# Feed-forward passes spread over the whole tile, and query products of two steps in one instruction

### Which function is being tuned?

```python
x = x + 0.5 * ffn(layernorm(x))
x = x + cell(layernorm(x))
x = x + 0.5 * ffn(layernorm(x))

def ffn(x):      # 64 experts of 64 hidden units, the 8 best weighted, the others by zero
    aff = x @ centroids.T
    idx = top_k(aff + expert_biases, 8)
    w = sigmoid(aff[idx]); w = w / (sum(w) + 1e-8)          # into cw at idx
    h = silu(einsum('td,edf->etf', x, W_up))
    y = einsum('etf,efd->etd', h, W_down)
    return silu(x @ Ws_up) @ Ws_down + einsum('etd,te->td', y, cw)

def cell(x):     # 8 heads, state S is 32 x 32 for each head and sequence
    xp = silu(x @ W_in.T); k, v, q, beta = ...              # four projections
    def step(S):
        kn = k / (norm(k) + 1e-6)
        S = tanh(beta * S + outer(v - S @ kn, kn))
        Sq = S @ q
        return S, Sq * silu(Sq)
    return scan(step) @ W_out.T                             # over 1,024 tokens
```

### Which lines change?

The passes follow each other without a gap: in the steady tiles a pass begins at step 44 of the tile before and has one gate in every second, even step. The silu of a chunk stands two steps ahead of its gate, thus in an even step too. TensorE's up-projections have two buffers in place of four, and the first two are placed ahead of the first gate. `times_q` is called in odd steps only, for two steps in one instruction. The routing of both tiles of a pass is merged (seven of its thirteen VectorE operations become one for both), and its slots move to steps 11 to 39; the copies X1P, X2P and BT are dropped for double buffers, the scaling of BN goes from VectorE to ScalarE, the cell's silu and output product are split into halves, keys are stored and loaded ahead of queries.

```diff
+FIRST_GATE, GATE_EVERY = 44, 2
+def gate_at(p, e):
+    if p == 0 or p == LAST_TILE_PASS:
+        return p * STEPS + 2 + e
+    if p == 1:
+        return STEPS + 2 + e * 41 // EC
+    if p == TILES and e >= BEFORE_TURN:
+        return TILES * STEPS + e - BEFORE_TURN
+    if p == TILES + 1:
+        return TILES * STEPS + 31 + e
+    return (p - 1) * STEPS + FIRST_GATE + GATE_EVERY * e
+def silu_at(p, e):
+    slow = p != 1 and p != TILES + 1 and not (p == TILES and e >= BEFORE_TURN)
+    return gate_at(p, e) - (2 if slow else 1)
+def deep(p):
+    return 4 if p in (0, LAST_TILE_PASS) else 2
...
             def times_q(j, t):
...
-                dve.wait_ge(s_done, n_of(j, t, 1) + 2)
-                dve.tensor_tensor(PQ[:, t // HALF, :, t % HALF, :].rearrange("p n g -> p g n"), SR[:, t % RING, :, 0:N], QB[:, t, :, :], ALU.mult).then_inc(pq_done, 1)
+                dve.wait_ge(s_done, n_of(j, t + 1, 1) + 2)
+                dve.tensor_tensor(PQ[:, t // HALF, :, t % HALF:t % HALF + 2, :].rearrange("p n t g -> p (t g) n"),
+                                  SR[:, t % RING:t % RING + 2, :, 0:N].rearrange("p t g n -> p (t g) n"),
+                                  QB[:, t:t + 2, :, :].rearrange("p t g n -> p (t g) n"), ALU.mult).then_inc(pq_done, 2)
...
             def background(k, slot):
+                for p in (k, k + 1):
+                    if ffns(p):
                         for e in range(EC):
+                            if 2 * gate_at(p, e) == 2 * STEPS * k + slot:
+                                gate(p, e)
...
-                    before = (j, t - 1) if t else (j - 1, STEPS - 1)
+                    before = (j, t - 3) if t > 1 else (j - 1, STEPS - 2)
...
                         outer(j, t, 1)
-                        if there(before[0]):
+                        if t % 2 == 1 and there(before[0]):
                             times_q(*before)
                         add(j, t, 1)
```

More of the change, by code:

```diff
@@ L27 @@
 QUARTERS = 4
[L28 to L66, removed]
@@ L69, in route_slots @@
-def route_slots(k):
[L71 to L78, removed]
+BUFS = 4
+FIRST_GATE, GATE_EVERY = 44, 2
+BEFORE_TURN = (STEPS - FIRST_GATE) // GATE_EVERY
+SHARED_UP, SHARED_SILU, SHARED_DOWN = 10, 14, 18
+LAST_TILE_PASS = TILES + 2
+def gate_at(p, e):
[8 more added lines that the diff above has]
+    return (p - 1) * STEPS + FIRST_GATE + GATE_EVERY * e
@@ new lines, in silu_at, with first_up_at, shared_at @@
+def silu_at(p, e):
+    slow = p != 1 and p != TILES + 1 and not (p == TILES and e >= BEFORE_TURN)
+    return gate_at(p, e) - (2 if slow else 1)
+def first_up_at(p, e):
+    if p in (0, 1, LAST_TILE_PASS):
+        return p * STEPS
+    if p == TILES + 1:
+        return gate_at(p, 0) - 2
+    return gate_at(p, 0) - 4 + 2 * e
+def deep(p):
+    return 4 if p in (0, LAST_TILE_PASS) else 2
+def shared_at(p):
+    if p == 0:
+        return 0, (60, 62, 64)
+    if p == TILES + 1:
+        return TILES, (70, 74, 78)
+    return p, (SHARED_UP, SHARED_SILU, SHARED_DOWN)
@@ new lines, in output_at @@
+def output_at(p):
+    if p == TILES:
+        return TILES, 45
+    if p == TILES + 1:
+        return TILES, 2 * STEPS - 1
+    return p, OUT_AT if p < TILES + 2 else 2 * STEPS - 1
+STATS, AGGR, EPS = (22, 38), (23, 39), 40
+XN, BIASED, MAX, REPLACE, CHOSEN, PICKED = (43, 46), 54, (55, 58), (59, 62), 63, 66
+TOTAL, SCALED, INVERSE, WEIGHTS = 67, 70, 71, (74, 75)
+ROUTE_DVE = (STATS, AGGR, EPS, XN, BIASED, MAX, REPLACE, CHOSEN, PICKED, TOTAL, SCALED, INVERSE, WEIGHTS)
+ROUTE_PE, ROUTE_ACT = (46, 47, 75), (47, 50, 78)
@@ new lines @@
+SECOND_HALF_SUMS, FIRST_HALF_SUMS = (4, 7, 11, 15, 19, 23), (68, 71, 75, 79, 83, 87)
+LAST_SUMS = (98, 100, 102, 104, 106, 108, 110, 112)
+CELL_SILU, CELL_PRODUCT, CELL_MATMUL, CELL_SUM = (90, 26), (98, 30), 31, 34
+X1_AT, OUT_AT = 86, 87
+INPUTS_DVE = (88, 89, 90, 94, 102, 105, 106, 107)
+INPUTS_PE = (94, 95, 97)
+INPUTS_ACT = (95, 97, 101, 103, 110, 114, 118, 122)
+PLACE_V = {GRP * r + GRP - 5 + 2 * b: (r + 1, b) for r in range(NGRP - 1) for b in range(B)}
+GD, GT, GA = 11, 3, 3
+PD, PP, PT, PA = 8, 2, 4, 8
@@ L143, in macaron_program @@
         VN = sb("VN", [P, 2, B, STEPS])
-        BN = sb("BN", [P, 2, B, STEPS])
-        BT = sb("BT", [P, 2, B, STEPS])
+        BN = [sb(f"BN{i}", [P, 2, B, STEPS]) for i in range(2)]
+        HB = sb("HB", [P, 2])
+        MID = sb("MID", [P, 1])
         KB = sb("KB", [P, STEPS, G, W1])
@@ L201, in there, with ffns, us_of @@
             return not isinstance(j, int) or 0 <= j < TILES
-        def ffns(k):
-            return [u for u, j in ((0, k), (1, k - 3)) if there(j)]
+        def ffns(p):
+            return [u for u, j in ((0, p), (1, p - 3)) if there(j)]
+        def us_of(p):
+            us = ffns(p)
+            return us, slice(us[0], us[-1] + 1), slice(P * us[0], P * us[-1] + P)
         def g_of(h):
@@ L281, in _, with route, cell_inputs @@
             pool.wait_ge(pool_consts, 3)
-            def route(u, j):
-                pool.wait_ge(gd[u], j * GD + 3)
-                pool.tensor_tensor(rstd[u][:], ve[u][:], POW[:, 0:1], ALU.pow).then_inc(gp[u], 1)
+            def route(p):
+                both = us_of(p)[1]
+                pool.wait_ge(gd, p * GD + 1)
+                pool.tensor_tensor(RSTD[:, both], VE[:, both], POW[:, both], ALU.pow).then_inc(gp, 1)
+            def cell_inputs(k):
+                pool.wait_ge(pd, k * PD + 3)
+                pool.tensor_tensor(RSTD[:, 2:3], VE[:, 2:3], POW[:, 2:3], ALU.pow).then_inc(pp, 1)
+                pool.wait_ge(pd, k * PD + 5)
+                pool.tensor_tensor(KSS[:, 1, :], KSS[:, 0, :], POW[:, 8:16], ALU.pow).then_inc(pp, 1)
             def iteration(k):
-                if there(k - 2):
-                    route(1, k - 2)
+                if k > 0 and ffns(k + 1):
+                    route(k + 1)
                 if there(k):
[L291 to L299, removed]
+                    cell_inputs(k)
+                if k == 0:
+                    route(1)
+            route(0)
             each_iteration(iteration)
@@ L337, in down @@
[L337 to L341, removed]
+                    pe.wait_ge(ga, p * GA + 1)
+                    for u in us:
+                        ins = pe.matmul(gate_ps[:, 256 + E * u:256 + E * u + E], XT[p % 2][:, u, :], CENT[:], start=True, stop=True)
+                else:
+                    pe.wait_ge(gd, p * GD + 11)
+                    for u in us:
+                        ins = pe.transpose(gate_ps[:, P * u:P * u + P], cw[u][:], IDENT[:])
@@ new lines, in route, with up @@
+                ins.then_inc(gt, 1)
+            def up(p, e):
+                us, both, cols = us_of(p)
+                if e == 0:
+                    pe.wait_ge(ga, (p + 1) * GA)
+                    if p == LAST_TILE_PASS:
+                        pe.wait_ge(pd, TILES * PD)
+                        pe.wait_ge(pa, TILES * PA)
+                if deep(p) == 2:
+                    pe.wait_ge(gated, p * EC + e - 1)
+                elif e >= deep(p) or p > 0:
+                    pe.wait_ge(gated, p * EC + max(0, e - deep(p) + 1))
+                if p == 0 and e % (EC // QUARTERS) == 0:
+                    pe.wait_ge(experts_in[e * QUARTERS // EC], 32)
+                to = up_ps[e % deep(p)]
+                pe.matmul(to[:, cols], WU[:, e, :, :], XT[p % 2][:, both, :], start=True, stop=True)
+                pe.matmul(to[:, 256 + cols.start:256 + cols.stop], SEL[:, 2 * e:2 * e + 2, :],
+                          CT[p % 2][:, both, :], start=True, stop=True).then_inc(up_done, 1)
@@ L342, in down, with shared_up @@
+            def shared_up(p):
+                us, both, cols = us_of(p)
+                if p == 0:
+                    pe.wait_ge(weights_in, 16 * 8)
+                pe.matmul(shared_ps[:, cols], WSU[:], XT[p % 2][:, both, :], start=True, stop=True).then_inc(shared_up_done, 1)
+            def down(p, e):
+                pe.wait_ge(gated, p * EC + e + 1)
+                if e == 0:
                     pe.matmul(acc_ps[:, 0:2 * D], IDENT[:], ZERO[:], start=True, stop=False)
+                us = ffns(p)
@@ L343, in down, with shared_down @@
                 for u in us:
-                    if e < EC:
-                        pe.wait_ge(gated, 2 * (k * EC + e) + 2)
-                        ins = pe.matmul(acc[u], HG[:, e % DEEP, u, :], WD[:, e, :], start=False, stop=False)
-                    else:
-                        ins = pe.matmul(acc[u], HSH[:, u, :], WSD[:], start=False, stop=(u == us[-1]))
+                    ins = pe.matmul(acc[u], HG[:, e % BUFS, u, :], WD[:, e, :], start=False, stop=(e == EC - 1 and u == us[-1]))
                 ins.then_inc(down_done, 1)
+            def shared_down(p):
+                pe.wait_ge(shared_silu_done, p + 1)
+                for u in ffns(p):
+                    pe.matmul(acc[u], HSH[:, u, :], WSD[:], start=False, stop=False)
@@ L370, in row_sums @@
                     pe.wait_ge(pq_done, j * STEPS + first + steps)
```

(230 more changed lines are left out.)

362 lines of the change are left out of this document (111 added, 251 removed).

### What does the profiler show before the change?

One profiled execution on the slowest core, in us unless ns is written; L12 is line 12 of the kernel. 1 busy time (PEld: TensorE's weight loads), 2 busy tenths in 40 slices (PEclk: granted clock), 3 DMA queues, 4 the chain that ended last, 5 costly groups with the idle time before them and its releaser, 6 DMA issues.

```text
span 1737.7 us, 41039 instructions
## 1 busy us (share of the span) xinstructions
PE 1202.6 (69%) x7100; PEld 1026.3 (59%) x7100; DVE 1591.5 (92%) x14616; ACT 1532.7 (88%) x7142; POOL 57.5 (3%) x72
## 2 busy tenths in 40 slices
PE   6574748677684967758497684858768485876486
PEld 5464737575563756647375663647656374765385
DVE  4599999999999999999999999999999999998984
ACT  3599999989998999999999999999999999998982
POOL 0000000000000000000000000000000000000000
PEclk9677769889696988969799796979979697897797
DMA  5715335090622609063270805418081441807200
GB/s 120 166 38 128 79 84 123 10 198 4 143 63 62 146 7 199 4 131 77 52 157 5 189 16 113 95 32 177 5 173 32 102 106 24 184 3 162 44 2 4
DMA packets 78838, 150.38 MB, mean 87 GB/s; under 512 B 53040, under 2 KB 62192, under 8 KB 62192
## 3 DMA queue, kind: packets, MB, share of 16 engines
q1 hardware_dynamic: 78576, 147.77, 39.1%
HBM read 142.41 MB, written 5.31 MB: 85 GB/s over the span
## 4 chain that ended last, share of the span: by engine, by line
DVE 43%; PE 21%; ACT 14%; issue 13%; DMA 5%; POOL 2%; SPq 2%; POOLq 0%; DVEq 0%; ACTq 0%
DVE PR L728 10%; DVE UU L740 8%; DVE WT L734 7%; DVE HG L673 6%; PE cell_ps L372 5%; DVE DEL L728 4%; ACT HS L472 4%; DVE PQ L748 4%; PE acc_ps L346 4%; ACT QS L531 3%; PE up L331 3%; PE up L332 3%; ACT qs_ps L531 3%; ACT SR L538 2%; DMA QB<-query_rows 2%
## 5 line engine op out<-in xcount | busy, mean ns | idle before, releaser
L728 DVE CUSTOM_DVE_ANT_0 PR<-SR,KB 128x33 f32<-128x33 f32 x4096 | 618.5, 189 | 49.7 <-ACT SR L538 37.5
L538 ACT ACTIVATE SR<-UU 128x64 f32<-128x64 f32 x2048 | 516.1, 252 | 87.6 <-DVE UU L740 59.7
L531 ACT ACTIVATE qs_ps<-SR,BT 128x32 f32<-128x32 f32 x2016 | 568.1, 282 | 11.3
L531 ACT ACTIVATE QS<-SR,BT 128x32 f32<-128x32 f32 x2016 | 523.9, 308 | 0.0
L346 PE MATMUL acc_ps<-WD,HG 128*128 128x128 f32 x2048 | 363.1, 293 | 151.9 <-DVE HG L673 148.5
L734 DVE TENSOR_TENSOR WT<-KB,DEL 128x64 f32<-128x64 f32 x2048 | 445.9, 218 | 11.9 <-issue 0.2
L346 PEld LDWEIGHTS acc_ps<-WD,HG 128*128 128x128 f32 x2048 | 285.6, 194 | 232.6 <-DVE HG L673 228.3
L748 DVE TENSOR_TENSOR PQ<-SR,QB 128x128 f32<-128x128 f32 x1024 | 383.6, 375 | 12.1 <-DMA QB<-query_rows 11.7
L728 DVE DVE_READ_ACCUMULATOR2_ANT DEL<- 128x1 f32 x4096 | 340.1, 83 | 0.8 <-issue 0.2
L372 PE MATMUL cell_ps<-PQ,IDENT 128*128 128x128 f32 (+1 forms) x2048 | 280.9, 278 | 0.0
L372 PEld LDWEIGHTS cell_ps<-PQ,IDENT 128*128 128x128 f32 x2048 | 267.8, 193 | 15.9 <-issue 5.3
(11 more groups left out here) (114 smaller groups left out, 1263.7 us busy)
## 6 DMA issues: line engine op xcount, KB each, us to landing
KB<-key_rows SPq DMA_DIRECT2D x256, 264.0 KB, 14.2
QB<-query_rows SPq DMA_DIRECT2D x256, 256.0 KB, 17.1
key_rows<-KT SPq DMA_DIRECT2D x64, 33.0 KB, 2.2
WU<-in_w_up SPq DMA_DIRECT2D x4, 512.0 KB, 6.7
WD<-in_w_down SPq DMA_DIRECT2D x4, 512.0 KB, 7.3
query_rows<-QT SPq DMA_DIRECT2D x64, 32.0 KB, 2.0
XA<-in_x SPq DMA_DIRECT2D x32, 32.0 KB, 2.1
out_y<-OT SPq DMA_DIRECT2D x32, 32.0 KB, 1.9
```

The costliest lines, as they stand in the source:

```text
L531: ins = act.activation(QS[h][:, hh, :], SR[:, (t - 1) % RING, g, 0:N], ACT.Identity, scale=beta[:, hh, h, t:t + 1])
L538: act.activation(SR[:, t % RING, g_of(h), 0:N], UU[:, g_of(h), :], ACT.Tanh).then_inc(s_done, 1)
L728: ins = dve.tensor_tensor_reduce(PR[:, g, :], SR[:, (t - 1) % RING, g, :], KB[:, t, g, :], 1.0, 0.0, ALU.mult, ALU.add, DEL[:, g:g + 1])
```

### How fast was the old version?

| | before |
|---|---|
| time, median of 3 runs | 1739.16 us (1738.69 to 1741.22) |
| profiled execution | 1739.72 us, span 1737.7 us |
| VectorE (DVE) busy | 1591.5 us, 92% |
| ScalarE (ACT) busy | 1532.7 us, 88% |
| TensorE (PE) busy | 1202.6 us, 69% |
| the pattern of transfers in the stretches repeats (one tile) | about every 102 us |
| gate, 128 columns / 256 columns, mean duration | 284 ns / 416 ns |
| VectorE's first product of a step waits for ScalarE's state | 37.5 us, 51 waits, longest 2.6 us |
| VectorE waits for the power of KSS (GpSimd), the squares KSQ (ScalarE), QB (DMA) | 9.1, 7.1, 11.7 us |
| granted clock of TensorE, 635 to 660, 660 to 685, 685 to 710 us | 0.56, 0.83, 1.00 of full speed |

### Faster or slower?

The edit cost 1.8% of the run time.

| | before | after |
|---|---|---|
| time, median | 1739.61 us (4 runs, 1738.69 to 1741.22) | 1771.21 us (4 runs, 1768.99 to 1772.91) |
| ratio, 95% interval | | 1.018 (1.0162 to 1.0198), 1.8% slower |
| profiled execution, span | 1737.7 us | 1767.2 us (run of 1768.99 us) |
| VectorE busy | 1591.5 us, 92% | 1643.7 us, 93% |
| granted clock of TensorE, 660 to 760 us | 0.86 of full speed | 0.93 of full speed |

The last two lines are worked out from the starts of the first product PR of each of the 1,024 steps in the trace; tiles are counted from 1. A bare step has no background work but gate and silu; its length is the median of the steps at the same place of tiles 4 to 14. Of the 29.5 us of span, 26.3 lie between the first step and the last; start and end of the kernel are 1.8 and 1.4 us longer.

A forecast was written before the change was run, and what follows sets the result against it. The VectorE-ScalarE chain of the cell's steps was taken to bound the kernel. Pairs 6.5 us a tile dearer against 7 us of savings gave net 0.5 us, 9 us over 16 tiles: 1730 us, range 1685 to 1772.

The forecast's parts named there:

- taking the product out of the even step only uncovers ScalarE's silu: Pairs of steps, VectorE and ScalarE: a pair becomes 3.08 us, a tile 98.6 us, 6.5 us more than before.
- The longer product adds an estimated 0.13 us, from the gate's durations at 128 and 256 columns: Odd step on VectorE: the double product lengthens the 1.78 us stretch to the next gated step's UU by 0.13 us.
- 0.5 less: Whole tile: 7 us of savings against 6.5 us of dearer pairs, net 0.5 us a tile, 9 us over 16 tiles.
- The savings of the background work and the waits: Per tile: state waits 2.3 us, KSS, KSQ and QB 1.7 mostly gone; merging and copies 1, hiding 2; 7 us.
- The way to the slower side that was named: TensorE idles between chunks, its clock falls, silus come late: 2 us a tile lost, 1770 us; slower overall given 0.37.

### Why was the prediction wrong?

Predicted were 1730 us, 9 us less than before (range 1685 to 1772); measured 1771.21 us, 31.6 us more.

- **The main cause of the loss: the products of two steps stand together in the odd step.** With the products taken in every step again, and all else of the change kept, the kernel took 1680.71 us: the double product alone costs 90 us, the rest of the change gives 59 us, and the difference is the 31.6 us lost. A single product holds VectorE (the time from its start to the next start) for 0.215 us in each step, the double one for 0.43 us in the odd one. The odd step thus goes from 1.42 to 1.70 us; the even one, with gate and silu, falls only from 1.53 to 1.46 us, since ScalarE, with the silu ahead of the state, and the latency of the state then hold the next step. That is 0.21 us a pair, or up to 108 us for 32 pairs in 16 tiles, not all of which carry a gate in each even step. The prediction had this mechanism, and a tile 6.5 us dearer by it ("taking the product out of the even step only uncovers ScalarE's silu").
- **The step that failed: "The longer product adds an estimated 0.13 us, from the gate's durations at 128 and 256 columns".** It added 0.215 us. Over 512 double products the missing 0.085 us are 44 us, more than the 9 us that were to be gained. The gate writes elements that lie side by side, the product elements 512 bytes apart; with the double product written side by side (a kernel whose sums then read wrong elements, so that only its time counts) the kernel took 1730.24 us, 41 us less, and the product held VectorE for 0.34 us, 0.125 more than a single one: nearly the term as predicted. The product's own row had hinted at it before: with 64 columns more than the sum UU it took 154 to 162 ns more, where 128 more columns of the gate took 132 ns (284 to 416 ns). From the page of the kernel before (mean ns behind the busy time):

```profile
L748 DVE TENSOR_TENSOR PQ<-SR,QB 128x128 f32<-128x128 f32 x1024 | 383.6, 375 | 12.1 <-DMA QB<-query_rows 11.7
L740 DVE TENSOR_TENSOR UU<-qs_ps,WT 128x64 f32<-128x64 f32 x1024 | 226.5, 221 | 1.3 <-issue 1.1
L740 DVE TENSOR_TENSOR UU<-QS,WT 128x64 f32<-128x64 f32 x1024 | 217.9, 213 | 0.9 <-issue 0.3
```

- **That this one term is as large as the whole miss, 44 against 41 us, is partly luck.** A tile of the middle (tiles 4 to 14) came out 2.9 us longer (102.4 to 105.3), where 0.5 less was forecast; over 16 tiles these 3.4 us would be 54. But the last tile, which the prediction counted like the others, took 95.6 us in place of 110.1, and its 14.5 us hid the difference.
- **Merging saves nothing while the results are scattered.** The prediction gave the merged product the cost of one start and 256 columns; two single products at the same place took 1770.54 us, the same as one double one. At 1.68 ns an element (0.215 us for 128, 0.43 us for 256) no cost of a start is visible in the chain. The gates, which write side by side, do show one: they hold VectorE for 0.20 us with 128 columns and 0.33 us with 256, an estimated 0.07 us a start. Whether merging would save that with products written in order no run shows.
- **That the place counts besides the work** is shown by the double product moved to the even steps: 1724.89 us, 46 us less with the same instructions. Moving the silu to the odd steps instead gave 1723.12 us, 48 us less.
- **The savings of the background work and the waits, forecast at 7 us a tile, were 6.2 in tiles 4 to 14.** Before, a tile of 102.4 us had 92.2 us of bare steps (32 of 1.53, 12 of 1.42, 20 of 1.31) and 10.2 us of the rest; after, 105.3 us have 101.3 us of bare pairs (32 of 3.165) and 4.0 us of the rest. VectorE's waits for the state (37.5 us before, 2.0 after), for KSS (9.1 and 1.8) and for QB (11.7 before, off the list after) went as said; that for the squares KSQ stayed at 7.1 us, and that for KB, to which ScalarE copies the values, grew from 9.3 to 14.9 us.
- **The way to the slower side that was named had the time (1770 us), but not the cause.** It was that gates three microseconds apart leave TensorE idle, so that its clock falls, and that with two buffers the silus come late. TensorE's clock did not fall: from 660 to 760 us the granted clock was 0.86 of full speed before and 0.93 after, and between passes before (635 to 660 us) it had been 0.56. ScalarE's silus waited 32.5 us for TensorE after (19.3 + 6.6 + 6.6), 26.5 us before; in the run with single products, which is 90 us faster, they waited 33.7 us.

### What carries over to other kernels?

In a chain that alternates between two engines, ask of each step which engine its next link waits for: work removed where the other engine holds the step gains little (here 0.07 of 0.215 us), and the same work put into a step without such a hold is paid in full and can even uncover the wait that it had covered. Read waits of a tenth of a microsecond from the distances of starts, since overlapping instructions hide them in lists of waits. To cost a longer instruction, scale the rows of that very instruction with its own access pattern, not those of another of the same size.

### What did the runs show of the hardware that was not expected?

A VectorE product of 256 fp32 elements a partition whose results lie 512 bytes apart took 594 ns and held the chain for 0.43 us; with the results side by side 419 ns and 0.34 us. In the scattered form the distance to the next start was proportional to the elements (0.215 us for 128, 0.43 us for 256), so one instruction of twice the length cost just what two cost. For gates, with results side by side, it was not (0.20 us for 128 columns, 0.33 us for 256).

The Trainium skill, page "VectorE: DVE Perf Modes", section "Mode 1× (REGULAR) — the baseline", says that this mode takes odd strides without assumptions, at one result a cycle. In these runs the rate does depend on the stride of the results: 128 more columns add 132 ns to a gate, whose results lie side by side, and 219 ns to a product with scattered ones (375 to 594 ns).
